# Product-key retrieval: three of eight heads by indirect row fetches, five left as a dense product

### What does this kernel compute?

```python
P, HEADS, NUM_KEYS, PK_TOPK, FINAL_TOPK = 2, 8, 64, 16, 16
q = (x @ Wq_pk).reshape(b, n, P, HEADS, DIM_KEY).transpose(2, 0, 1, 3, 4)
sim = jnp.einsum('pbnhd,pkhd->pbnhk', q, pk_keys)
scores, idx = jax.lax.top_k(sim, PK_TOPK)
index = (idx[0][..., :, None] + (idx[1] * NUM_KEYS)[..., None, :]).reshape(b, n, HEADS, 256)
score = (scores[0][..., :, None] + scores[1][..., None, :]).reshape(b, n, HEADS, 256)
final_scores, pk_idx = jax.lax.top_k(score, FINAL_TOPK)
kv_scores = jax.nn.softmax(final_scores, axis=-1)
ind = jnp.take_along_axis(index, pk_idx, axis=-1) + offsets[None, None, :, None]   # head * 4096
k = jnp.einsum('bnhk,bnhkd->bnhd', kv_scores, keys_table[ind])
v = jnp.einsum('bnhk,bnhkd->bnhd', kv_scores, values_table[ind])
```

### What does the change do?

Heads 0 to 4 stay as they were (25 jobs, 800 chunks). For heads 5 to 7, VectorE finds for each token the numbers of the 16 table rows: it also takes the position of each of the 16 best pairs among the 50 candidates, and picks the row number that stands at that position. GpSimd then fetches these rows, one indirect DMA for each of the 16 ranks (128 rows of 512 bytes), ScalarE multiplies each fetched [128, 128] block by the weights of its tokens, and TensorE sums the 16 blocks with 16 f32 matmuls against the identity, which also transposes them. One tile and one of these heads is called a draw: there are 54, with 864 indirect DMAs, scalings and matmuls, and two buffers for the fetched rows. The three draws of the first tile stand ahead of the loop. A subtraction that GpSimd did once for each job goes to VectorE (`split_lo`), a copy of the normalised input is left out, and the scores of the two lists go through one PSUM bank one after the other.

```diff
+        jobs = [(g, h) for g in range(GROUPS_OF) for h in range(DENSE_HEADS)]
+        PER_GROUP = DENSE_HEADS * CHUNKS
+        total = len(jobs) * CHUNKS
+        draws = [(t, j) for t in range(TILES) for j in range(DRAWN_HEADS)]
...
+        later_tiles = range(GROUP_TILES[0], TILES)
+        pieces_until = {slot_start(t) + i: (t, i) for t in later_tiles for i in range(TILE_TURNS)}
+        project_at = {slot_start(t) + PROJECT_AT: t + 1 for t in later_tiles if GROUP_TILES[0] + 1 < t + 1 < TILES}
+        mark_at = {slot_start(t) + MARK_AT[h]: (t, h) for t in later_tiles for h in range(DENSE_HEADS)}
+        exp_at = {slot_start(t) + EXP_AT: t for t in later_tiles if slot_start(t) + EXP_AT >= 0}
+        log_at = {slot_start(t) + LOG_AT: group_of[t] for t in later_tiles if t + 1 in first_tile}
+        draw_at = {slot_start(t + 1) + DRAW_AT + DRAW_STEP * j: DRAWN_HEADS * t + j
+                   for t in range(GROUP_TILES[0] - 1, TILES) for j in range(DRAWN_HEADS)}
+        first_drawn = DRAWN_HEADS * (GROUP_TILES[0] - 1)
...
             @block.gpsimd
             def _(pool):
@@ -916,54 +967,74 @@
                 for r in range(TOP):
                     last = nc.gpsimd.memset(inverse[:, r:r + 1], 1.0 / (TOP - r))
                 last.then_inc(consts, 1)
-                for k in range(len(jobs)):
-                    pool.wait_ge(mid_made, k + 1)
-                    nc.gpsimd.tensor_tensor(parts[:, k % 2, 2, 0:width(k)], left[:, 0:width(k)],
-                                            parts[:, k % 2, 1, 0:width(k)], ALU.subtract).then_inc(lo_made, 1)
+                for j in range(DRAWN_HEADS):
+                    last = nc.gpsimd.memset(first_row[:, j, :], float((DENSE_HEADS + j) * KEYS * KEYS))
+                last.then_inc(consts, 1)
+                for m, (t, j) in enumerate(draws):
+                    pool.wait_ge(rows_found, m + 1)
+                    if m >= 2:
+                        pool.wait_ge(drawn_made, m - 1)
+                    for r in range(TOP):
+                        nc.gpsimd.indirect_dma_start(drawn[:, m % 2, r, :], None, I["rows"][:, :],
+                                                     bass.IndirectOffsetOnAxis(ap=row_of[:, t % 2, j, r:r + 1], axis=0)
+                                                     ).then_inc(drawn_landed[m % 2], 16)
...
+                def add_drawn(m, r):
+                    if r == 0:
+                        take_bank(7, drawn_copied, m + 1)
+                    pe.wait_ge(scaled, TOP * m + r + 1)
+                    at_col = P * (1 + m % DRAWN_HEADS)
+                    made_now = nc.tensor.matmul(ps[:, 7, at_col:at_col + P], drawn[:, m % 2, r, :], core.ident[:, :],
+                                                start=(r == 0), stop=(r == TOP - 1))
+                    if r == TOP - 1:
+                        made_now.then_inc(drawn_made, 1)
 
                 def spread_chunk(n):
...
+                sims(2, 1)
+                for m in range(first_drawn - 1):
+                    for r in range(TOP):
+                        add_drawn(m, r)
+                for h in range(DENSE_HEADS):
+                    mark(1, h)
                 turn(0)
-                project(first_tile[1])
-                sims(first_tile[1])
-                total = len(jobs) * CHUNKS
+                for r in range(TOP):
+                    add_drawn(first_drawn - 1, r)
+                project(3)
+                sims(3, 0)
...
+                            sims(project_at[n - 3 * (side + 1)], side)
+                    if n in mark_at:
+                        mark(*mark_at[n])
+                    for q in range(DRAW_TURNS):
+                        if n - 3 - q in draw_at:
+                            for r in range(TOP // DRAW_TURNS):
+                                add_drawn(draw_at[n - 3 - q], q * (TOP // DRAW_TURNS) + r)
                     k, c = n // CHUNKS, n % CHUNKS
...
+                def scale_drawn(m, r):
+                    t, j = draws[m]
+                    if r == 0:
+                        act.wait_ge(drawn_landed[m % 2], 16 * TOP * (m // 2 + 1))
+                        act.wait_ge(weights_made, t + 1)
+                    nc.scalar.activation(drawn[:, m % 2, r, :], drawn[:, m % 2, r, :], ACT.Copy,
+                                         scale=weight[:, t % 2, j, r:r + 1]).then_inc(scaled, 1)
+
+                def copy_drawn(m):
+                    act.wait_ge(drawn_made, m + 1)
+                    if m >= 2:
+                        act.wait_ge(drawn_stored[m % 2], 16 * (m // 2))
+                    at_col = P * (1 + m % DRAWN_HEADS)
+                    nc.scalar.activation(drawn_out[:, m % 2, :], ps[:, 7, at_col:at_col + P], ACT.Copy).then_inc(drawn_copied, 1)
 
                 def split_hi(k):
                     act.wait_ge(turned, k + 1)
...
+                        log_sums(log_at[n])
+                    if n - 1 in mark_at and mark_at[n - 1][1] in (3, DENSE_HEADS - 1):
+                        copy_marks(mark_at[n - 1][0], mark_at[n - 1][1] // 4)
+                    for q in range(DRAW_TURNS):
+                        if n - q in draw_at:
+                            for r in range(TOP // DRAW_TURNS):
+                                scale_drawn(draw_at[n - q], q * (TOP // DRAW_TURNS) + r)
+                    if n - DRAWN_AFTER in draw_at:
+                        copy_drawn(draw_at[n - DRAWN_AFTER])
...
+                    steps.do(nc.vector.tensor_copy(idf[:, :, :, :], ids[:, :, :, :]))
+                    steps.add(nc.vector.tensor_copy(vals[:, 0, HEADS:, :], idf[:, 0, DENSE_HEADS:, :]))
+                    steps.do(nc.vector.scalar_tensor_tensor(vals[:, 1, HEADS:, :], idf[:, 1, DENSE_HEADS:, :], float(KEYS),
+                                                            first_row[:, :, :], ALU.mult, ALU.add))
                     for (a, n, w), lo in zip(STRIPS, STRIP_AT):
                         steps.add(nc.vector.tensor_tensor(
                             cand[:, :, lo:lo + n * w].rearrange("p h (a b) -> p h a b", b=w),
-                            vals[:, 0:HEADS, a:a + n].unsqueeze(3).to_broadcast([P, HEADS, n, w]),
-                            vals[:, HEADS:, 0:w].unsqueeze(2).to_broadcast([P, HEADS, n, w]), ALU.add))
+                            vals[:, 0, :, a:a + n].unsqueeze(3).to_broadcast([P, HEADS + DRAWN_HEADS, n, w]),
+                            vals[:, 1, :, 0:w].unsqueeze(2).to_broadcast([P, HEADS + DRAWN_HEADS, n, w]), ALU.add))
                         if a in (2, 8):
                             yield
...
                         for h in range(HEADS):
                             steps.add(nc.vector.max(fvals[:, h, lo:lo + 8], cand[:, h, :]))
                         yield
                         steps.settle()
+                        for j in range(DRAWN_HEADS):
+                            steps.add(nc.vector.max_index(place[:, j, lo:lo + 8], fvals[:, DENSE_HEADS + j, lo:lo + 8], cand[:, DENSE_HEADS + j, :]))
+                        steps.settle()
                         for h in range(HEADS):
                             steps.add(nc.vector.match_replace(cand[:, h, :], fvals[:, h, lo:lo + 8], cand[:, h, :], LOWEST))
                         yield
...
+                    for h in range(DENSE_HEADS):
+                        if DENSE_HEADS * t + h >= 2:
+                            dve.wait_ge(marks_made, DENSE_HEADS * t + h - 1)
+                        steps.do(nc.vector.tensor_tensor(onehot[:, (DENSE_HEADS * t + h) % 2, :, :, :],
                                                          idf[:, :, h, :].unsqueeze(2).to_broadcast([P, 2, KEYS, TOP]),
                                                          count64[:, :, :].unsqueeze(1).to_broadcast([P, 2, KEYS, TOP]), ALU.is_equal))
                         yield
-                        nc.vector.tensor_tensor(onehot[:, h % 2, 0, :, :], onehot[:, h % 2, 0, :, :],
+                        nc.vector.tensor_tensor(onehot[:, (DENSE_HEADS * t + h) % 2, 0, :, :], onehot[:, (DENSE_HEADS * t + h) % 2, 0, :, :],
                                                 rows_of(depth16[:, h, :], KEYS), ALU.mult).then_inc(onehots, 1)
                         yield
-                    dve.wait_ge(exped, t + 1)
-                    if t == first_tile[g] and g:
-                        dve.wait_ge(logged, g)
-                    i, n = t - first_tile[g], GROUP_TILES[g]
-                    nc.vector.tensor_reduce(sums[:, i, :], fvals[:, :, :], AX.X, ALU.add).then_inc(summed, 1)
+                        if h < DRAWN_HEADS:
+                            j = h
+                            product = rest[:, :, :, :].rearrange("p s h n -> p (s h n)")[:, 0:TOP * PAIRED].rearrange(
+                                "p (r n) -> p r n", n=PAIRED)
+                            steps.do(nc.vector.tensor_tensor(at_place[:, :, :], rows_of(place16[:, j, :], PAIRED), count64[:, 0:PAIRED, :],
+                                                             ALU.is_equal))
```

(166 more changed lines are left out.)

176 lines of the change are left out of this document (97 added, 79 removed).

### Where does the old version spend its time?

How to read it: one execution, slowest core, us unless ns; L and a number is a source line. 1 busy time by engine, 2 the same in 40 slices (tenths; PEclk the granted TensorE clock), 3 DMA queues, 4 the chain that set the end, 5 groups by cost and what they waited for, 6 DMA issues and landing times. The chain is left out here.

```text
span 4245.8 us, 53642 instructions
## 1 busy us (share of the span) xinstructions
PE 3526.9 (83%) x16301; PEld 1999.4 (47%) x16486; DVE 2720.9 (64%) x7350; ACT 1398.4 (33%) x2560; POOL 385.5 (9%) x394
## 2 busy tenths in 40 slices
PE   5348889999999999999899987876788561999877
PEld 4235545444444445444455555544466340444353
DVE  3688868887886888555456661236554456999822
ACT  2214434444444444444332222004332335000033
POOL 1000000000000000000100000214000000444500
PEclk8679989999999999999999997888899675999968
DMA  0103344344334444344200001000000004000000
GB/s 8 56 18 93 91 101 95 86 92 97 85 85 107 89 93 92 86 117 99 55 26 23 23 23 64 0 17 1 17 0 1 0 3 99 1 0 0 0 7 6
DMA packets 140288, 207.46 MB, mean 49 GB/s; under 512 B 35087, under 2 KB 119384, under 8 KB 134684
## 3 DMA queue, kind: packets, MB, share of 16 engines
q1 hardware_dynamic: 140059, 204.72, 20.2%
HBM read 115.69 MB, written 10.03 MB: 30 GB/s over the span
## 5 line engine op out<-in xcount | busy, mean ns | idle before, releaser
L988 PE MATMUL psum<-pk_W,pk_kv 128*128 128x512 f32 (+1 forms) x2560 | 1204.9, 552 | 10.1 <-issue 9.7
L1229 DVE SCALAR_TENSOR_TENSOR pk_W<-psum,pk_E 128x512 f32<-128x512 f32 (+1 forms) x1280 | 810.1, 633 | 428.6 <-ACT pk_E L1094 393.6
L1094 ACT ACTIVATE pk_E<-psum 128x512 f32<-128x512 f32 (+1 forms) x1280 | 708.9, 554 | 998.3 <-PE psum L978 997.9
L988 PEld LDWEIGHTS psum<-pk_W,pk_kv 128*128 128x128 f32 x2560 | 465.8, 191 | 174.1 <-issue 27.6
L977 PE MATMUL psum<-pk_stack,pk_spread 128*128 128x512 bf16 (+1 forms) x1171 | 420.4, 359 | 78.5 <-DVE pk_W L1229 49.4
L2829 PE MATMUL psum<-tree_w,tree_x 128*128 128x512 bf16 x1692 | 382.5, 381 | 113.2 <-PEq L120 90.9
L978 PE MATMUL psum<-pk_stack,pk_spread 128*128 128x512 bf16 (+1 forms) x1280 | 459.7, 359 | 18.0 <-DMA pk_stack<-pk_marks 9.7
L977 PEld LDWEIGHTS psum<-pk_stack,pk_spread 128*128 128x128 bf16 x1280 | 125.2, 98 | 441.4 <-DVE pk_W L1229 344.4
L2829 PEld LDWEIGHTS psum<-tree_w,tree_x 128*128 (+1 forms) x1728 | 168.6, 99 | 313.5 <-issue 123.6
L2900 DVE COPY_PREDICATED leaf_acc<-leaf_path,psum 128x512 f32<-128x512 uint32 x468 | 309.9, 727 | 6.1 <-PE psum L2829 3.3
L978 PEld LDWEIGHTS psum<-pk_stack,pk_spread 128*128 128x128 bf16 x1280 | 125.7, 98 | 242.1 <-issue 232.5
(11 more groups left out here) (560 smaller groups left out, 4816.7 us busy)
## 6 DMA issues: line engine op xcount, KB each, us to landing
pk_kv<-in_kv SPq DMA_DIRECT2D x40, 2048.0 KB, 8.1
pk_stack<-pk_parts SPq DMA_DIRECT2D x768, 64.0 KB, 2.5
pk_stack<-pk_marks SPq DMA_DIRECT2D x256, 64.0 KB, 2.6
peer_soft_kv<-peer_kept SPq DMA_DIRECT2D x32, 288.0 KB, 2.7
peer_kept<-pk_made SPq DMA_DIRECT2D x32, 256.0 KB, 2.1
tree_weights_x<-in_tree_w SPq DMA_DIRECT2D x32, 256.0 KB, 4.6
pk_stack<-pk_parts SPq DMA_DIRECT2D x192, 32.0 KB, 2.0
dft_cos<-in_cos SPq DMA_DIRECT2D x1, 2596.5 KB
```

The source lines that it names most:

```text
L988: nc.tensor.matmul(ps[:, 4, 0:N], kv[:, k % 2, c, :], W[:, n % 3, 0:N], start=(c == 0), stop=(c == CHUNKS - 1)).then_inc(acc_done, 1)
L1094: nc.scalar.activation(E[:, n % 2, 0:width(k)], ps[:, 2 + n % 2, 0:width(k)], ACT.Exp).then_inc(e_made, 1)
L1229: nc.vector.scalar_tensor_tensor(W[:, n % 3, 0:width(k)], ps[:, n % 2, 0:width(k)], TOP + 0.5, E[:, n % 2, 0:width(k)], ALU.is_gt, ALU.mul ...
```

### How fast was the old version?

| | us |
|---|---|
| time, median of 3 | 4247.71 (4247.35 to 4257.94) |
| the profiled execution | 4247.48 |
| its span | 4245.8 |
| TensorE matmuls busy | 3526.9 (83%) |
| VectorE busy | 2720.9 (64%) |
| ScalarE busy | 1398.4 (33%) |
| GpSimd busy | 385.5 (9%) |
| TensorE's mean granted clock, share of full speed | 0.91 |

### What did the forecast say?

TensorE was to pace the wide groups, VectorE the first; the loop falls from 1806 to 1578 us, about 30 us are added ahead of it, 200 us less in sum: 4050 us, 8 times in 10 between 3940 and 4190.

### Faster or slower?

The edit saved 6.4% of the run time.

The kernel after the change takes 3979.82 us (median; 3971.94 to 3987.92), against 4247.53 us before: 0.9364 of the time, 95% interval 0.9341 to 0.9388. That is 268 us less. The time lies inside the range forecast, 70 us under the value given.

A forecast was written before the change was run, and what follows sets the result against it.

The forecast's parts named there:

- TensorE sets the pace of a wide group: Groups that also serve four tiles: TensorE needs some 338 us for a group, VectorE near 310.
- VectorE's own load: Group with choosing: 110 us for 160 chunks, plus 190 and 10, near 310 us of VectorE.
- The sums cost TensorE 7.5 us for each draw, 90 for a group: TensorE in a group: four f32 matmuls over 64 rows took 2.07 us, so 16 take about 7.5, 12 draws 90.
- A wide group takes 355 us: Group serving four tiles, 395 us before: TensorE some 338, VectorE near 310, taken as 355 because they hinder each other.
- TensorE's sum: TensorE's work in a wide group: 206 + 90 + four tiles' 39 + transposes, some 338 us.
- the two engines in each other's way: Wide group: TensorE (some 338 us) and VectorE (near 310), so evenly loaded, hinder each other; 355 us taken.
- The first group is paced by VectorE and takes 285 us: First group of the loop: VectorE paces it, 291 us before with VectorE busy for 233; about 285 after.
- 30 us more ahead of the loop: Ahead of the loop: first two tiles choose longer and tile 0's draws must end, about 30 us more.
- The loop hides the fetches if each takes GpSimd under 1.8 us: GpSimd: 864 indirect DMAs in one row on one engine, each taken as under 1.8 us, hidden by the loop.
- The other side of the forecast: GpSimd: at 2.1 us each the indirect DMAs need 1,814 us and become the pace, near 4280 us; slower given 0.10.
- the loop was forecast too long: Whole loop: about 285 + 3 x 355 + 228 = 1578 us against 1806 before.

### Why was the prediction right, and which of its terms were off?

**Main cause.** The kernel got faster because 480 of 1,280 dense chunks are gone and the 54 draws that replace them cost half of what they save. (A draw is one tile of 128 tokens and one head: 16 fetches, scalings and sums.) With the draws left out altogether the kernel took 0.8732 of the time before, with them 0.9364: dropping three heads' dense work saves 539 us of 4247.5, the draws take 268 us back. For one tile and one head the dense way cost 10.0 us, the draw costs 5.0.

**TensorE sets the pace of a wide group, one that also chooses the rows for four tiles.** Right, but with VectorE close behind. When 12 of the 16 sums of each draw were left out, TensorE's busy time in such a group fell by 31 us and the group by 19 to 21; when VectorE was relieved of 37 us in it, by leaving out its search for the row numbers, the group fell by 7 to 14. VectorE's own load was forecast well: it was busy for 283 us, where the forecast had near 310 with the gaps between its small instructions. The scaling on ScalarE, which the forecast left out, fitted in: 61 us of a wide group, ScalarE busy for 171 of 335.

**The sums cost TensorE 7.5 us for each draw, 90 for a group.** This is the term that was mis-sized most. It was taken from four matmuls over 64 rows in 2.07 us, first to last (which would even give 8.3 us for 16), in a stretch at the clock's lower level, as a window of the kernel before shows (granted clock 0.51):

```profile
580.90:587.20 6.30, 6.30 (x18) 3.74 (x18) 2.05 (x3) 2.05 (x4) 0.00 (x0) 0.51 0.27 60
```

Measured at the full clock between two chunks, 16 blocks take 3.6 us: 43 us for a group. Leaving out 144 of a group's 192 sums took 31 us of TensorE's busy time, 0.22 us each, which is the same price.

**A wide group takes 355 us.** It took 332 to 338, against 393 before, a fall of 57. The pieces can be read off: 96 chunks and 12 heads' marks less (124 + 12 us; a head's marks lengthened a chunk by 1.0 us), the sums 43 more, a new wait of 14 us at the change of group, and 16 us more of TensorE's waits on W, the weights that VectorE writes. They were 22.3 us after the change, against 6.5 in a wide group before (total, times, longest):

```profile
PE psum L977 <- DVE pk_W L1229: 6.5, 12, 1.9
```

The pieces make a fall of 63, and the 6 us more are not taken apart; the slower clock behind the wait is among them. So two misses had opposite signs: the forecast had TensorE's sum too high by 47 us and allowed 17 us for the two engines in each other's way, where TensorE waited for 36 (22.3 for W, 13.9 at the change of group). That the total came out nearer than the largest term is in part luck.

The wait at the change of group was made by the change itself, and the forecast did not have it: the kernel now lays out the tables of a group's first job with only some seven chunks of 1.29 us left of the job before, while the 32 issues on SyncE's queue take over 20 us. With 8 issues instead of 32 at three of these points the three groups took 45 us less.

**The first group is paced by VectorE and takes 285 us.** It took 293, against 291 before. The reason given, VectorE, did not follow from the rows even before the change: VectorE was busy for 233 of the 291 us, but TensorE for 238, and TensorE waited 30.6 us for W and 19.7 for tables still on their way:

```profile
PE psum L977 <- DVE pk_W L1229: 30.6, 63, 2.8
...
PE psum L977 <- DMA pk_stack<-pk_marks: 10.0, 3, 8.9
PE psum L978 <- DMA pk_stack<-pk_marks: 9.7, 1, 9.7
```

After it, leaving out VectorE's search (34 us of its work there) gave 12 us, halving the fetches 19, leaving out three quarters of the sums 9, and with all draws left out the group took 220. No single engine holds it. The draws cost 73 us there through fetches, scaling, VectorE and TensorE together, and how these share out is left open.

**30 us more ahead of the loop.** It was 12 us.

**The loop hides the fetches if each takes GpSimd under 1.8 us.** They were hidden in the wide groups, but by their actual price and not by that limit. A fetch takes 1.25 us of GpSimd from start to start, 192 of them 240 of the 335 us of a wide group, and with half of them gone the wide groups took 1 to 5 us less. At 1.8 us 192 fetches would need 346 us, more than the group has. In the first group they were not hidden: it lost 19 us when half were gone. A higher price makes the kernel lose: with every fetch issued twice, 2.5 us for each one used, it took 4773 us. The other side of the forecast, near 4280 us at 2.1 us a fetch, was too kind. From 4773 us, 0.4 us less for each of 864 fetches gives an estimate of 4427, and by the same line the gain would be gone at about 1.9 us. The forecast took the 1,814 us of fetching as the length of the whole loop; in fact the last draw's sums end 150 us before the loop does, and no fetch runs in that time.

The 57 us by which the loop was forecast too long (1578 against 1521) are all in the three wide groups (3 x 355 against 1007, 58 us), and 18 more came from ahead of it.

### What carries over to other kernels?

Where each output row needs 16 rows of 4,096, fetching them can be cheaper than a dense product, here 5.0 us against 10.0 for one tile and one head, even with the sums on an engine that is already full. Price one tile and one head in every engine, and for DMAs issued by GpSimd take the step from start to start (1.25 us here), not the busy time (0.94). Check the price against the stretch that has to hide it, and not against the whole loop. A matmul's price is read between two neighbours at the clock in which it will run. After a restructuring look at the places where one group hands over to the next: a layout that had a whole job's time before may now start too late.

### What did the runs show of the hardware that was not expected?

An indirect DMA of 128 rows holds GpSimd for 0.94 us and the next starts 0.30 us later, whether the rows have 512 bytes or 128 (the second fetch of each pair in the run with doubled fetches).

Some fetches take 1.2 to 1.9 us. GpSimd and VectorE in the timeline after the change:

```profile
1122.14 1.22 DVE L1311 TENSOR_TENSOR pk_onehot<-pk_idf,pk_count 128x2048 bf16<-128x2048 bf16 x1
1122.23 1.94 POOL L978 DMA_INDIRECT pk_drawn<-in_rows,pk_row_of  x1 [1.66 <-issue]
...
1125.20 1.62 DVE L1324 TENSOR_TENSOR pk_rest<-pk_at_place,pk_cand 128x800 f32<-128x800 bf16 x1
1125.73 1.87 POOL L978 DMA_INDIRECT pk_drawn<-in_rows,pk_row_of  x1 [0.30 <-issue]
```

Each of these began while VectorE ran an instruction that takes two tensors from SBUF, and ended about 0.8 us behind it (1124.17 against 1123.36; 1127.60 against 1126.82), as if it had started its work only then. The lateness follows what was left of VectorE's instruction: under the one-hot comparison in the first view, fetches that began with 0.15, 0.45 and 1.13 us of it left took 0.97, 1.27 and 1.94 us, and those that began in its last 10 ns took 0.95. VectorE's own instruction kept its length. A fetch that began beside a MAX8, a reduction or the instruction that writes W, which takes one of its inputs from PSUM, took at most 1.12 us. Of 192 fetches in a wide group 17 took over 1.15 us; GpSimd had room there, so little hangs on it.

The Trainium skill, "SBUF — State Buffer", section "Who interferes with whom", says that a VectorE instruction with two SBUF inputs contends with a GpSimd instruction that reads SBUF, and calls the port pair that the two share an exclusive lock. The trace agrees: the fetch takes its row numbers from a tile in SBUF, and one that began under such an instruction ended 0.74 to 0.82 us behind it in all 17 late cases.

VectorE's product of 800 elements, which reads one input with a stride and writes f32, took 1.62 us, while the reduction over the same 800 took 0.98 and the bf16 comparison of 800 took 0.57 to 0.61. The search for row numbers is 3.5 us for each draw, and nearly half of it is this one instruction.
